# Second cross attention: one 128-row product of six pieces per head pair in place of three 64-row products, keys and queries laid out through DRAM

## The chip, the cores and the metric

The kernel runs on one core of one Trainium2 chip. The metric is the device time of one execution in microseconds (us); lower is better. TensorE (PE) multiplies matrices, VectorE (DVE), ScalarE (ACT) and GpSimd (POOL) work on tiles in SBUF and PSUM, and SyncE (SP) issues the transfers, which 16 DMA engines carry out. Each engine works through its own list in order and waits on semaphores.

## What is computed

The program is a two-layer block over `x` (32 batches x 64 tokens x 128). The change lies in the fourth of its five parts, the second cross attention (layer 1): each batch's 64 queries attend to 1601 context rows, in 16 heads of 8 dimensions, with a mask.

```python
qm = _split_heads(q @ Wq.T + bq)          # 32 x 16 x 64 x 8
km = _split_heads(k @ Wk.T + bk)          # 32 x 16 x 1601 x 8
vm = _split_heads(v @ Wv.T + bv)
scores = jnp.einsum('bnlh,bnph->bnlp', qm, km) / np.sqrt(HEAD_DIM).astype(np.float32)
scores = jnp.where(attention_mask[:, None, None, :], scores, MASK_FILL)
attn = jax.nn.softmax(scores, axis=-1)
out = jnp.einsum('bnlp,bnph->bnlh', attn, vm)   # then merged and @ Wo.T + bo
```

## The kernel before

`cross_attention_1` goes over the 32 batches; the 1601 context rows are 13 chunks of 128 (the last has 65). Precision comes from pieces: a float32 key is written as the sum of three bf16 pieces `k_part[0..2]`, made in turn: ScalarE rounds (`first_part`), GpSimd subtracts (`keys_rest`), ScalarE rounds the rest (`second_part`), GpSimd subtracts again (`keys_last`). Queries are split in the same way on GpSimd.

In `keys[u]` (three buffers) 64 rows hold one head pair: 16 dimensions (two heads of 8) x 4 rows, three of them key pieces and the fourth a row of ones that carries the shift. A half of the array (64 rows) takes one head pair; the two halves work at the same time on two pairs. `exp_scores(b, j)` makes the scores of chunk j of batch b: 4 pairs x 3 query pieces x 2 halves = 24 products of 64x128 weights with 128 columns. `weigh` multiplies exponentials by values, and ScalarE's exponential stands between the two.

SP's `move_keys(x, i)` copies piece i of batch x from `k_part` to its places: four transfers from SBUF to SBUF, each to 32 partitions (every fourth one). Twelve such transfers bring one batch.

Beside `exp_scores` of batch b, the `setup` slots (table `SETUP`: slot 2j and 2j+1 go with chunk j) do the next batches' work: `max` (`pair_scores`: leading pieces only, to find each query's maximum, for batch b+1), `vals` (values of b+1), `keys` (projection of the keys of b+3), `top` (the maximum is turned and put into the shift row, for b+1), `sums`. The first `max` slot of batch b (slot 0) waits in `moved(pe, b + 1)` until all key transfers of batch b+1 have landed. All setup results go through three PSUM banks. VectorE takes the maxima with the mask's fill added (`take_maxima`), and `exp_scores(b, 0)` waits for VectorE's `take_top` of its batch.

Buffers: three `keys`, two `ctxT`, two `vals`, three `prob`. SP loads the context of b+3 after the last `vals` slot of b+1 (slot 9).

Of the kernel before, what the change touches and what calls it, by code (L numbers as in the profile page):

```python
# [981 lines left out]
def first_of_largest(dve, step, score, rank, top, hit, order, picked=None):  # L982
# [13 lines left out]
            "out_stored", "packed_ready", *(f"sorted_loaded{i}" for i in range(len(SLOT_GROUPS))))  # L996
# [12 lines left out]
def moe_top1(nc, io, x_tok, ident, sems):  # L1009
# [4 lines left out]
    with ExitStack() as stack:  # L1014
# [754 lines left out]
def feed_forward(nc, x_tok, ident, t):  # L1769

    NF = FF // P
    with ExitStack() as stack:
# [77 lines left out]
        def _(dve):  # L1850
# [31 lines left out]
SLOTS = 2 * NCH  # L1882

SETUP = {0: ("max", 0), 1: ("vals", 0), 2: ("max", 1), 3: ("sums", 0), 4: ("max", 2), 5: ("vals", 1), 6: ("max", 3),
         7: ("vals", 2), 8: ("max", 4), 9: ("vals", 3), 10: ("max", 5), 12: ("max", 6), 13: ("max", 7), 14: ("max", 8),
         16: ("max", 9), 17: ("keys", 0), 18: ("max", 10), 19: ("keys", 1), 20: ("max", 11), 21: ("keys", 2),
         22: ("max", 12), 23: ("keys", 3), 25: ("top", 0)}
# [14 lines left out]
def setup_turns():  # L1902
# [9 lines left out]
    for b in range(-1, B):  # L1912
        for v in range(SLOTS):
            at = setup_at(b, v)
            if at[0]:
                turn[at], n = n, n + (2 if at[0] == "max" else 1)
# [8 lines left out]
def cross_attention_1(nc, io, x_tok, ident):  # L1925
# [10 lines left out]
    QUERIES = 2 * PAIRS  # L1936
    SCALE = float(np.float32(1.0) / np.sqrt(np.float32(HD)))
    turn = setup_turns()
    with ExitStack() as stack:
        m = Memory(nc, stack, "xa1")  # L1940
        wq, bq = m.sb("wq_pieces", [P, PAIRS, P]), m.sb("bq_pieces", [P, PAIRS])
        bk = m.sb("bk", [P, 1])
        wk, wv, wo = m.sb("wkT", [P, D]), m.sb("wvT", [P, D]), m.sb("woT", [P, D])
        bv, bo = m.sb("bv", [P, D]), m.sb("bo", [P, D])
        own_pair = m.sb("own_pair", [P, 2])
# [3 lines left out]
        q = m.sb("q", [P, PAIRS, NT * P])  # L1949
        ctxT = [m.sb(f"ctxT{u}", [P, N_CTX]) for u in range(2)]  # L1950
        mask_row = [m.sb(f"mask_row{u}", [P, N_CTX], U8) for u in range(2)]
        mask_col = m.sb("mask_col", [P, B, NCH], U8)
        key_fill = m.sb("key_fill", [P, B, NCH])
        fill_row = m.sb("fill_row", [P, N_CTX])
        kf = m.sb("kf", [P, N_CTX])
        k_rest = m.sb("k_rest", [P, N_CTX])
        k_part = [m.sb(f"k_part{i}", [P, N_CTX], BF16) for i in range(3)]
        keys = [m.sb(f"keys{u}", [P, PAIRS, NK], BF16) for u in range(3)]
        vals = [m.sb(f"vals{u}", [P, NCH, 8, 32]) for u in range(2)]
        q_rest = m.sb("q_rest", [P, PAIRS, 2, S])  # L1960
        qb_top = [m.sb(f"qb_top{u}", [P, PAIRS, 2, S], BF16) for u in range(2)]
        qb = [[m.sb(f"qb{u}{i}", [P, PAIRS, 2, S], BF16) for i in range(3)] for u in range(2)]
        prob = [m.sb(f"prob{u}", [P, H * S]) for u in range(3)]
        junk = m.sb("junk", [P, 2, 512])
        tops = m.sb("tops", [P, 2 * PAIRS, len(PIECES)])
        top = m.sb("top", [P, 2 * PAIRS])
        top_hi = m.sb("top_hi", [P, 2 * PAIRS], BF16)
        top_parts = m.sb("top_parts", [P, PAIRS, 2, 64])
# [9 lines left out]
        pool_chain = m.sem("pool_chain")  # L1978
# [7 lines left out]
        key_fill_ready = m.sem("key_fill_ready")  # L1986
# [4 lines left out]
        qb_top_ready = m.sem("qb_top_ready")  # L1991
        qb_rest_ready = m.sem("qb_rest_ready")
# [21 lines left out]

        def emptied(eng, kind, x, i):

            eng.wait_ge(s_free, turn[kind, x, i] + (2 if kind == "max" else 1))
# [6 lines left out]
        def _(sp):  # L2024
            def load_consts():
                for dst, src in ((wq[:, :, :], "L1_xattn_WqT3"), (bq[:, :], "L1_xattn_bq3"), (wv[:, :], "L1_xattn_WvT"),
                                 (wo[:, :], "L1_xattn_WoT"), (own_pair[:, :], "own_pair"), (mask_col[:, :, :], "mask_col")):
                    sp.dma_start(dst, io[src]).then_inc(consts, 16)
                load_row(sp, bv[:, :], io["L1_xattn_bv"], consts)
                load_row(sp, bo[:, :], io["L1_xattn_bo"], consts)  # L2030
# [19 lines left out]
            for u in range(3):  # L2050
                sp.dma_start(flat(keys[u][3::4, :, :]).bitcast(F32), io["ones_row"][0:1, :].broadcast_to([P // 4, PAIRS * NK // 2])).then_inc(presets, 16)
            for u in range(2):
                sp.dma_start(vals[u][:, :, :, :].rearrange("p j k d -> p (j k d)"),
                             io["vals_row"][0:1, :].broadcast_to([P, NCH * 8 * 32])).then_inc(presets, 16)
            load(1)
            sp.wait_ge(presets, N_PRESETS)
            for i in range(3):
                move_keys(0, i)
            for i in range(3):
                move_keys(1, i)  # L2060
            for b in range(-1, B):
                if 2 <= b + 2 < B:
                    move_keys(b + 2, 0)
                if b + 3 < B:
                    load(b + 3)
                for i in (1, 2):
                    if 2 <= b + 2 < B:
                        move_keys(b + 2, i)

        @block.gpsimd  # L2070
        def _(pool):
            step = Chain(pool, pool_chain)
            pool.memset(top_parts[:, :, :, :], 0.0).then_inc(parts_cleared, 1)
            pool.wait_ge(consts, 16 * N_CONSTS)

            def keys_rest(x):
                pool.wait_ge(part_ready[0], x + 1)
                pool.tensor_tensor(k_rest[:, :], kf[:, :], k_part[0][:, :], ALU.subtract).then_inc(rest_ready, 1)  # L2078

            def keys_last(x):  # L2080
                pool.wait_ge(part_ready[1], x + 1)
                moved(pool, x - 1)
                pool.tensor_tensor(k_part[2][:, :], k_rest[:, :], k_part[1][:, :], ALU.subtract).then_inc(part_ready[2], 1)  # L2083

            def in_block(dst, x):
                return pool.tensor_tensor(dst, q[:, :, x * S:(x + 1) * S].unsqueeze(2).broadcast_to([P, PAIRS, 2, S]),
# [206 lines left out]
        def _(act):  # L2293
# [13 lines left out]
            for k in range(QUERIES):  # L2307
# [4 lines left out]
                if k == 0:  # L2312
                    second_part(0)
# [244 lines left out]
```

## Time and profile before

| | |
|---|---|
| time, median of 3 runs | 1814.92 us (1809.66 to 1819.16) |
| the profiled execution's own time | 1824.18 us |
| its span | 1822.3 us |
| PE busy | 1527.7 us, 84% of the span |
| DVE busy | 1224.4 us, 67% |
| ACT busy | 784.1 us, 43% |
| POOL busy | 537.2 us, 29% |
| the second cross attention's batches | about 684 to 1590 us |

Times are those of one profiled execution, whose own time is 1.9 us above its span. A busy share is an average over five parts with different limits, so what the changed part is worth is read from its own stretch, 684 to 1590 us, and there from one batch.

### The profile page before, as it was taken

How to read it: one execution, taken by the hardware profiler on the slowest of the kernel's cores; microseconds unless marked ns; L12 is line 12 of the kernel's file. 1: busy time of each engine (PE TensorE's matmuls, PEld its weight loads, DVE VectorE, ACT ScalarE, POOL GpSimd, SP SyncE). 2: the span in 40 equal slices, each digit the busy share in tenths (PEclk: the TensorE clock that was granted, in tenths of full speed). 3: DMA queues.
4: the chain of work that ended last, by engine and by line, in shares of the span. 5: the costliest groups of instructions: out<-in, count | busy, mean ns of one | idle time of the engine just before them, and what ended most of it. 6: DMA issues, size and time to landing. Idle time of an engine off the chain costs nothing. (4 is left out here: it accounts for less than half of the span.)

```text
span 1822.3 us, 55595 instructions
## 1 busy us (share of the span) xinstructions
PE 1527.7 (84%) x23067; PEld 1055.0 (58%) x23067; DVE 1224.4 (67%) x3859; ACT 784.1 (43%) x1082; POOL 537.2 (29%) x344
## 2 busy tenths in 40 slices
PE   5887676987769369999999999999999999858637
PEld 3555454654545227667676666767667676634427
DVE  4455474678843658788888888888888878456413
ACT  2233212233333226555665655656565565511214
POOL 0001000014411136354453534445353444000044
PEclk8899886998869789999999999999999999979669
DMA  7797002000000412121222212122131211000275
GB/s 282 270 340 294 14 1 65 0 1 1 0 1 0 171 67 96 59 102 62 93 81 74 99 59 98 61 93 91 64 102 60 94 65 68 3 10 1 72 252 185
DMA packets 62821, 161.66 MB, mean 89 GB/s; under 512 B 12914, under 2 KB 33045, under 8 KB 62240
## 3 DMA queue, kind: packets, MB, share of 16 engines
q1 hardware_dynamic: 61088, 155.23, 24.2%
q8 instruction: 170, 2.79, 0.6%
q0 software_dynamic: 1504, 3.17, 0.5%
q14 instruction: 59, 0.48, 0.1%
HBM read 112.80 MB, written 6.66 MB: 66 GB/s over the span
## 5 line engine op out<-in xcount | busy, mean ns | idle before, releaser
L2324 ACT ACTIVATE xa_prob<-xa_ps_e,xa_key_fill 128x1024 f32<-128x1024 f32 (+1 forms) x416 | 458.5, 1113 | 366.4 <-PE xa_ps_e L2201 364.4
L2361 DVE CUSTOM_DVE_ANT_0 xa_junk<-xa_ps_s,xa_fill_row 128x512 f32<-128x512 f32 x768 | 490.4, 688 | 72.0 <-PE xa_ps_s L2163 33.8
L2201 PE MATMUL xa_ps_e<-xa_qb,xa_keys 64*128 64x128 bf16 x9984 | 349.3, 217 | 9.0 <-DVE xa_qb L2385 8.3
L2201 PEld LDWEIGHTS xa_ps_e<-xa_qb,xa_keys 64*128 64x128 bf16 x9984 | 289.6, 95 | 115.1 <-issue 52.3
L2214 PE MATMUL xa_ps_o<-xa_prob,xa_vals 128*32 128x192 f32 (+1 forms) x3328 | 203.9, 333 | 0.5 <-ACT xa_prob L2324 0.4
L2163 PE MATMUL xa_ps_s<-xa_keys,xa_qb_top 64*128 64x512 bf16 x768 | 148.0, 382 | 22.5 <-DVE xa_tops L2361 11.6
L2078 POOL TENSOR_TENSOR xa_k_rest<-xa_kf,xa_k_part 128x1601 f32<-128x1601 f32 x32 | 103.5, 3234 | 180.7 <-ACT xa_k_part L2300 180.7
L2142 PE MATMUL xa_ps_s<-xa_ctxT,xa_wkT 128*128 128x512 f32 (+1 forms) x256 | 123.1, 570 | 28.7 <-DMA xa_ctxT<-in_ctxT 28.7
L2108 POOL TENSOR_SCALAR xa_fill_row<-xa_mask_row 128x1601 f32<-128x1601 uint8 x32 | 48.9, 1529 | 311.1 <-DVE xa_top_parts L2378 298.4
L2347 DVE SCALAR_TENSOR_TENSOR xa_kf<-xa_ps_s,xa_bk,xa_mask_row 128x512 f32<-128x512 f32 (+1 forms) x128 | 80.6, 632 | 68.5 <-PE xa_ps_s L2142 68.2
L2148 PE MATMUL xa_ps_s<-xa_wvT,xa_ctxT 128*128 128x128 f32 (+1 forms) x832 | 124.6, 289 | 0.0
L2217 PEld LDWEIGHTS xa_ps_o<-xa_prob,xa_vals 128*32 128x32 f32 (+1 forms) x3328 | 108.4, 110 | 26.8
L2217 PE MATMUL xa_ps_o<-xa_prob,xa_vals 128*32 128x64 f32 (+1 forms) x3328 | 122.6, 219 | 0.0
L2148 PEld LDWEIGHTS xa_ps_s<-xa_wvT,xa_ctxT 128*128 128x128 f32 (+1 forms) x832 | 99.0, 187 | 22.3 <-DVE xa_vals L2396 8.4
L2083 POOL TENSOR_TENSOR xa_k_part<-xa_k_rest,xa_k_part 128x1601 bf16<-128x1601 f32 x32 | 104.1, 3253 | 22.1 <-issue 14.5
L2214 PEld LDWEIGHTS xa_ps_o<-xa_prob,xa_vals 128*32 128x32 f32 (+1 forms) x3328 | 70.9, 109 | 47.5 <-issue 31.5
L443 ACT ACTIVATE xa_prob<-xa_ps_s,xa_shift 128x512 f32<-128x512 f32 x64 | 37.2, 593 | 103.9 <-DVE xa_shift L474 103.9
L2395 DVE COPY xa_vals<-xa_ps_s 128x384 f32<-128x384 f32 (+1 forms) x128 | 61.3, 479 | 24.1 <-PE xa_ps_s L2148 22.0
L1545 POOL TENSOR_TENSOR attn_keys<-attn_kT,ffn_own 128x2048 f32<-128x2048 f32 x4 | 23.0, 5748 | 179.7 <-DVE attn_kT L1723 179.7
L325 PE MATMUL xa_ps_s<-xa_ctxT,xa_fold 128*64 128x512 f32 (+1 forms) x256 | 57.5, 599 | 19.0 <-DMA xa_ctxT<-in_ctxT_by_chunk 13.8
L2142 PEld LDWEIGHTS xa_ps_s<-xa_ctxT,xa_wkT 128*128 128x128 f32 x256 | 40.4, 194 | 51.5 <-issue 26.9
L2163 PEld LDWEIGHTS xa_ps_s<-xa_keys,xa_qb_top 64*128 64x128 bf16 x768 | 37.2, 93 | 50.1 <-DVE xa_tops L2361 44.5
(354 smaller groups left out, 2404.3 us busy)
## 6 DMA issues: line engine op xcount, KB each, us to landing
xa_keys<-xa_k_part SPq DMA_DIRECT2D x384, 100.1 KB, 2.5
xa_ctxT<-in_ctxT_by_chunk SPq DMA_DIRECT2D x16, 1601.0 KB, 9.8
xa_ctxT<-in_ctxT SPq DMA_DIRECT2D x32, 800.5 KB, 4.8
xa_ctx<-in_ctx SPq DMA_DIRECT2D x32, 768.0 KB
moe_weights<-in_L_ffn_w SPq DMA_DIRECT2D x23, 578.0 KB, 5.6
xa_mask_row<-in_mask_row SPq DMA_DIRECT2D x32, 200.1 KB, 5.3
xa_vals<-in_vals_row SPq DMA_DIRECT2D x2, 1664.0 KB, 11.7
moe_sorted_x<-moe_empty_row SPq DMA_DIRECT2D x1, 2967.0 KB
```

The costliest lines, as they stand in the source:

```text
L2078: pool.tensor_tensor(k_rest[:, :], kf[:, :], k_part[0][:, :], ALU.subtract).then_inc(rest_ready, 1)
L2083: pool.tensor_tensor(k_part[2][:, :], k_rest[:, :], k_part[1][:, :], ALU.subtract).then_inc(part_ready[2], 1)
L2142: pe.matmul(out[:, 0:w], wk[:, :], ctxT[x % 2][:, c:c + w], start=True, stop=True).then_inc(s_full, 1)
L2148: last = pe.matmul(out[0:r, (j % 4) * D:(j % 4 + 1) * D], ctxT[x % 2][:, j * P:j * P + r], wv[:, :], start=True, stop=True)
L2163: pe.matmul(ps_s[:, (k + t) % BANKS, 0:w], flat(qb_top[x % 2][rows, a, :, :]), keys[x % 3][rows, a, c:c + w], start=True, stop=True).then_ ...
L2201: last = pe.matmul(ps_e[0:r, k % 2, t, a * P:(a + 1) * P], keys[b % 3][rows, a, j * P:j * P + r], flat(qb[b % 2][i][rows, a, :, :]), start ...
L2214: pe.matmul(ps_o[32 * k:32 * k + 32, 0:3 * S], vals[b % 2][0:r, j, k, :], p[0:r, 3 * S * k:3 * S * (k + 1)], start=(j == 0), stop=(j == NC ...
L2217: last = pe.matmul(ps_o[32 * k:32 * k + 32, 3 * S:4 * S], vals[b % 2][0:r, j, 4 + k, :], p[0:r, (A_HEADS + k) * S:(A_HEADS + k + 1) * S], ...
L2324: act.activation(prob[u % 3][0:r, :], flat(ps_e[0:r, k % 2, :, :]), ACT.Exp, bias=key_fill[0:r, b, j:j + 1], scale=SCALE).then_inc(e_free, 1)
L2347: dve.scalar_tensor_tensor(out=kf[:, c:c + w], in0=src[:, 0:w], scalar=bk[:, 0:1], in1=mask_row[x % 2][:, c:c + w], op0=ALU.add, op1=ALU.m ...
L2361: dve.tensor_tensor_reduce(spare[:, 0:w], src[:, 0:w], fill_row[:, c:c + w], 1.0, -3.0e38, ALU.add, ALU.max, tops[:, PAIRS * t + a, piece: ...
L2395: dve.tensor_copy(dst[:, :, 0:4, 0:3 * HD], src[:, :, 0:cut].rearrange("p j (k d) -> p j k d", k=4))
```

## The change

The 128 rows of `keys[u]` now belong to one head pair (8 pairs, so the buffer has `2 * PAIRS` of them). Rows 0 to 47 and 80 to 127 are six groups of 16 dimensions: leading key piece at 0, 80 and 112, second at 16 and 96, third at 32. The queries' rows beside them hold query pieces 0, 0, 0, 1, 1, 2, so one product sums six piece products. Rows 48 to 79 carry the mask's fill (48 and 65) and the shift (64). `exp_scores` is 8 products of 128x128 weights in place of 24. The maxima use rows 0 to 63 for one pair and 64 to 127 (with `q_low`) for the other; since the fill is in the product, VectorE only reduces.

A piece goes out to DRAM (`store_key`, one transfer) and comes back once per group (`load_key`): six loads to 16 partitions each. The fill goes the same way to two single partitions (`load_fill`). Query pieces are made once by ScalarE and VectorE, stored, and loaded for two batches (`load_queries`); GpSimd only spreads them (`expand_queries`, two operations in place of five). `first_part` stands ahead of a batch's chunks and `second_part` behind the third (before: behind the second and the fifth). `top` is slot 24, not 25. Semaphores of the last part's weights are allocated further out.

```diff
+        PLACES = ((0, 80, 112), (16, 96), (32,))
+        MOVES = 16 * (sum(map(len, PLACES)) + 2)
+        FILL_ROWS = (48, 65)
+        SHIFT_ROW = 64
...
-            def move_keys(x, i):
+            def store_key(x, i):
+                if i == 0:
+                    moved(sp, x - 2)
+                sp.wait_ge(part_ready[i], x + 1)
+                sp.dma_start(kd[x % 2, i], k_part[i][:, :]).then_inc(keys_stored[i], 16)
+
+            def load_key(x, i):
                 if i == 0:
                     scored(sp, x - 3)
-                sp.wait_ge(part_ready[i], x + 1)
-                for a in range(PAIRS):
-                    sp.dma_start(keys[x % 3][i::4, a, 0:N_CTX], k_part[i][a::PAIRS, :]).then_inc(keys_moved[x % 2], 16)
+                stored(sp, x, i)
+                for at in PLACES[i]:
+                    sp.dma_start(keys[x % 3][at:at + 16, :, :], kd[x % 2, i].rearrange("(r a) n -> r a n", a=2 * PAIRS)).then_inc(keys_moved[x % 2], 16)
...
+            def load_fill(x):
+                sp.wait_ge(fill_stored, 16 * (x + 1))
+                for at in FILL_ROWS:
+                    sp.dma_start(keys[x % 3][at:at + 1, :, :], fd[x % 2:x % 2 + 1, :, :]).then_inc(keys_moved[x % 2], 16)
...
             for b in range(-1, B):
-                if 2 <= b + 2 < B:
-                    move_keys(b + 2, 0)
+                x = b + 2
+                if b >= 0 and b % 2 == 0 and x < B:
+                    load_queries(x // 2)
+                if 2 <= x < B:
+                    store_key(x, 0)
+                    load_key(x, 0)
+                    store_fill(x)
+                    store_key(x, 1)
                 if b + 3 < B:
                     load(b + 3)
-                for i in (1, 2):
-                    if 2 <= b + 2 < B:
-                        move_keys(b + 2, i)
+                if 2 <= x < B:
+                    load_key(x, 1)
+                    store_key(x, 2)
+                    load_key(x, 2)
+                    load_fill(x)
...
-                pe.wait_ge(e_free, k - 1)
-                for a in range(PAIRS):
-                    for i in range(3):
-                        for t in range(2):
-                            rows = slice(64 * t, 64 * t + 64)
-                            last = pe.matmul(ps_e[0:r, k % 2, t, a * P:(a + 1) * P], keys[b % 3][rows, a, j * P:j * P + r],
-                                             flat(qb[b % 2][i][rows, a, :, :]), start=(i == 0), stop=(i == 2))
+                pe.wait_ge(e_free, max(k - 1, QUERIES))
+                for a in range(2 * PAIRS):
+                    last = pe.matmul(ps_e[0:r, k % 2, a // PAIRS, a % PAIRS * P:(a % PAIRS + 1) * P], keys[b % 3][:, a, j * P:j * P + r],
+                                     flat(qb[b % 3][:, a, :, :]), start=True, stop=True)
...
             for b in range(B):
+                if 2 <= b + 2 < B:
+                    first_part(b + 2)
                 for j in range(NCH):
...
-                    if j == 1 and 2 <= b + 2 < B:
-                        first_part(b + 2)
-                    if j == 4 and 2 <= b + 2 < B:
+                    if j == 2 and 2 <= b + 2 < B:
                         second_part(b + 2)
...
-                        dve.tensor_tensor_reduce(spare[:, 0:w], src[:, 0:w], fill_row[:, c:c + w], 1.0, -3.0e38, ALU.add, ALU.max,
-                                                 tops[:, PAIRS * t + a, piece:piece + 1]).then_inc(s_free, 1)
+                        dve.tensor_reduce(tops[:, PAIRS * t + a, piece:piece + 1], src[:, 0:PIECES[piece][1]], X, ALU.max).then_inc(s_free, 1)
```

SP's list for one batch of the loop, before: the context and mask of batch b+3 and the twelve key transfers of batch b+2.

```order
L2036 DMA xa_ctxT<-in_ctxT 128x1601
L2037 DMA xa_mask_row<-in_mask_row 128x1601
L2044 DMA xa_keys<-xa_k_part 32x1601 x12
```

SP's list for one batch of the loop, of the changed kernel (an odd batch; an even one begins with the three loads of query rows below). `xa_keys_by_row`, `xa_fill_by_pair` and `xa_queries_by_row` are the tensors in DRAM.

```order
L2089 DMA xa_q_rows<-xa_queries_by_row 48x8x128
L2091 DMA xa_q_low_rows<-xa_queries_by_row 32x4x128
L2056 DMA xa_keys_by_row<-xa_k_part 128x1602
L2063 DMA xa_keys<-xa_keys_by_row 16x12816 x3
L2068 DMA xa_fill_by_pair<-xa_fill 8x1602
L2056 DMA xa_keys_by_row<-xa_k_part 128x1602
L2049 DMA xa_ctxT<-in_ctxT 128x1601
L2050 DMA xa_mask_row<-in_mask_row 128x1601
L2063 DMA xa_keys<-xa_keys_by_row 16x12816 x2
L2056 DMA xa_keys_by_row<-xa_k_part 128x1602
L2063 DMA xa_keys<-xa_keys_by_row 16x12816
L2073 DMA xa_keys<-xa_fill_by_pair 1x12816 x2
```

Twelve transfers with 32 rows of 1601 elements have become three stores of 128 rows, six loads of 16 rows with 12816 elements each, and two loads to a single row; each load stands behind the store that it reads.

PE's list at the end of a batch, before: scores of the last chunk, two weighings, the turned maxima (`xa_top_parts`), the last weighing, and the next batch's first scores.

```order
L2201 MATMUL xa_ps_e<-xa_qb,xa_keys 65x128 x24
L2214 MATMUL xa_ps_o<-xa_prob,xa_vals 32x192 x4
L2217 MATMUL xa_ps_o<-xa_prob,xa_vals 32x64 x4
L2179 MATMUL xa_ps_s<-all_ident,xa_top_parts 128x128 x4
L2214 MATMUL xa_ps_o<-xa_prob,xa_vals 32x192 x4
L2217 MATMUL xa_ps_o<-xa_prob,xa_vals 32x64 x4
L2201 MATMUL xa_ps_e<-xa_qb,xa_keys 128x128 x24
L2163 MATMUL xa_ps_s<-xa_keys,xa_qb_top 128x512 x2
```

PE's list at the same place, of the changed kernel.

```order
L2260 MATMUL xa_ps_e<-xa_qb,xa_keys 65x128 x8
L2241 MATMUL xa_ps_s<-xa_ident_bf,xa_top_parts 32x128 x8
L2273 MATMUL xa_ps_o<-xa_prob,xa_vals 32x192 x4
L2276 MATMUL xa_ps_o<-xa_prob,xa_vals 32x64 x4
L2260 MATMUL xa_ps_e<-xa_qb,xa_keys 128x128 x8
L2224 MATMUL xa_ps_s<-xa_keys,xa_qb 128x512
L2224 MATMUL xa_ps_s<-xa_keys,xa_q_low 128x512
```

The scores are 8 products where 24 stood, and the turned maxima now stand ahead of all three weighings. The `max` products of the next batch (L2224) still follow the first scores of a batch, and they are where PE waits for that batch's keys.

## Rows read from the trace of the kernel before

**Rows 1.** The page: busy shares; then 40 slices of the span.

```profile
PE 1527.7 (84%) x23067; PEld 1055.0 (58%) x23067; DVE 1224.4 (67%) x3859; ACT 784.1 (43%) x1082; POOL 537.2 (29%) x344
...
PE   5887676987769369999999999999999999858637
DVE  4455474678843658788888888888888878456413
PEclk8899886998869789999999999999999999979669
DMA  7797002000000412121222212122131211000275
```

**Rows 2.** Busy time by stretch: PE, PEld, DVE, ACT, POOL, clock, DMA share, GB/s.

```profile
939.00:1223.00 284.00, 275.75 (x5826) 196.31 (x5822) 230.90 (x820) 168.12 (x149) 129.03 (x80) 1.00 0.24 82
...
1143.50:1171.90 28.40, 27.79 (x582) 19.85 (x586) 23.04 (x84) 17.02 (x15) 12.14 (x9) 1.00 0.24 83
```

**Rows 3.** Instructions of line L2400, one per batch: first and last start.

```profile
L2400 DVE COPY xa_sums<-xa_ps_o x32: 411/415/424, 710.8 to 1589.6; 128x256 f32<-128x256 f32 x32
```

**Rows 4.** Timeline, PE, one group of scores and what follows.

```profile
1152.56 0.67 PEld L2201 LDWEIGHTS xa_ps_e<-xa_qb,xa_keys 64*128 64x128 bf16 x24
1152.57 0.84 PE L2201 MATMUL xa_ps_e<-xa_qb,xa_keys 64*128 64x128 bf16 x24
...
1153.19 0.10 PEld L2163 LDWEIGHTS xa_ps_s<-xa_keys,xa_qb_top 64*128 64x128 bf16 x2
```

**Rows 5.** Timeline at the end of a batch: maxima turned, then the next scores.

```profile
1142.02 0.66 PE L2179 MATMUL xa_ps_s<-all_ident,xa_top_parts 128*128 128x128 f32 x4
...
1142.77 0.69 DVE L2385 TENSOR_TENSOR xa_qb<-xa_ps_s,xa_qb_top 128x512 bf16<-128x512 f32 x1 [0.61 <-issue]
...
1143.52 0.67 PEld L2201 LDWEIGHTS xa_ps_e<-xa_qb,xa_keys 64*128 64x128 bf16 x24 [0.43 <-DVE xa_qb L2385]
```

**Rows 6.** Timeline, SP and the key pieces of one batch; then the next boundary.

```profile
1147.56 1.53 ACT L2300 ACTIVATE xa_k_part<-xa_kf 128x1601 bf16<-128x1601 f32 x1
...
1149.17 2.91 SPq L2044 DMA_DIRECT2D xa_keys<-xa_k_part  x4
1149.18 3.23 POOL L2078 TENSOR_TENSOR xa_k_rest<-xa_kf,xa_k_part 128x1601 f32<-128x1601 f32 x1 [5.52 <-ACT xa_k_part L2300]
...
1156.08 6.29 SPq L2044 DMA_DIRECT2D xa_keys<-xa_k_part  x8
1156.53 3.26 POOL L2083 TENSOR_TENSOR xa_k_part<-xa_k_rest,xa_k_part 128x1601 bf16<-128x1601 f32 x1
...
1173.37 0.38 PE L2163 MATMUL xa_ps_s<-xa_keys,xa_qb_top 64*128 64x512 bf16 x2
```

**Rows 7.** Transfers by destination and source: count, KB each, median us to landing.

```profile
xa_keys<-xa_k_part SPq DMA_DIRECT2D x384, 100.1 KB, 2.5
xa_ctxT<-in_ctxT SPq DMA_DIRECT2D x32, 800.5 KB, 4.8
xa_mask_row<-in_mask_row SPq DMA_DIRECT2D x32, 200.1 KB, 5.3
xa_vals<-in_vals_row SPq DMA_DIRECT2D x2, 1664.0 KB, 11.7
...
all_ident<-in_ident SPq DMA_DIRECT2D x1, 64.0 KB, 1.9
...
xa_bq<-in_L_xattn_bq SPq DMA_DIRECT2D x1, 0.5 KB, 2.0
```

**Rows 8.** Busy time of the key products' engines in a stretch of transfers.

```profile
1157.00:1160.00 3.00, 1.94 (x48) 1.36 (x48) 1.00 0.90 308
```

**Rows 9.** Timeline, SP: first key transfers; then ScalarE's exponentials by line.

```profile
633.26 39.56 SPq L2044 DMA_DIRECT2D xa_keys<-xa_k_part  x24
...
L2324 ACT ACTIVATE xa_prob<-xa_ps_e,xa_key_fill x416: 1097/1114/1122, 684.5 to 1587.7; 128x1024 f32<-128x1024 f32 x128, 65x1024 f32<-65x1024 f32 x11
```

**Rows 10.** Timeline, VectorE: two maxima, one behind the other.

```profile
1151.58 0.69 DVE L2361 CUSTOM_DVE_ANT_0 xa_junk<-xa_ps_s,xa_fill_row 128x512 f32<-128x512 f32 x1 [0.23 <-PE xa_ps_s L2163]
1152.20 0.08 DVE L2361 DVE_READ_ACCUMULATOR2_ANT xa_tops<- 128x1 f32 x1
1152.20 0.69 DVE L2361 CUSTOM_DVE_ANT_0 xa_junk<-xa_ps_s,xa_fill_row 128x512 f32<-128x512 f32 x1
```

More of the change, by code:

```diff
@@ L1915, in setup_turns @@
             if at[0]:
-                turn[at], n = n, n + (2 if at[0] == "max" else 1)
+                turn[at], n = n, n + (2 if at[0] in ("max", "top") else 1)
     turn["sums", B - 1, 0], n = n, n + 1
@@ L2013, in moved, with stored @@
                 eng.wait_ge(keys_moved[x % 2], MOVES * (x // 2 + 1))
+        def stored(eng, x, i):
+            need(eng, keys_stored[i], 16 * (x + 1))
         def emptied(eng, kind, x, i):
-            eng.wait_ge(s_free, turn[kind, x, i] + (2 if kind == "max" else 1))
+            eng.wait_ge(s_free, turn[kind, x, i] + (2 if kind in ("max", "top") else 1))
         def scored(eng, b):
@@ new lines, in store_fill, with store_queries @@
+            def store_fill(x):
+                moved(sp, x - 2)
+                sp.wait_ge(fill_ready, x + 1)
+                sp.dma_start(fd[x % 2], fill[:, :]).then_inc(fill_stored, 16)
+            def load_fill(x):
+                sp.wait_ge(fill_stored, 16 * (x + 1))
+                for at in FILL_ROWS:
+                    sp.dma_start(keys[x % 3][at:at + 1, :, :], fd[x % 2:x % 2 + 1, :, :]).then_inc(keys_moved[x % 2], 16)
+            def store_queries(g):
+                some = Q_GROUPS[g]
+                sp.wait_ge(e_free, g + 1)
+                for slot in range(3):
+                    sp.dma_start(qd[slot, :, some], q_part[0][:, some]).then_inc(q_stored[g], 16)
+                sp.wait_ge(q_parts_ready, g + 1)
+                for slot, i in ((3, 1), (4, 1), (5, 2)):
+                    sp.dma_start(qd[slot, :, some], q_part[i][:, some]).then_inc(q_stored[g], 16)
@@ L2052, in _ @@
+            store_key(0, 0)
+            sp.wait_ge(presets, 16 * 3)
+            load_key(0, 0)
+            store_key(0, 1)
+            load(1)
+            load_key(0, 1)
+            store_queries(0)
+            store_fill(0)
+            store_key(0, 2)
+            load_key(0, 2)
+            load_fill(0)
+            load_queries(0)
+            for u in (1, 2):
+                preset_keys(u)
             for u in range(2):
                 sp.dma_start(vals[u][:, :, :, :].rearrange("p j k d -> p (j k d)"),
-                             io["vals_row"][0:1, :].broadcast_to([P, NCH * 8 * 32])).then_inc(presets, 16)
@@ L2074, in _ @@
+            pool.memset(zero[:, :], 0.0).then_inc(parts_cleared, 1)
+            pool.memset(fill[:, N_CTX:NK], 0.0).then_inc(parts_cleared, 1)
+            for part in k_part:
+                pool.memset(part[:, N_CTX:NK], 0.0).then_inc(parts_cleared, 1)
             pool.wait_ge(consts, 16 * N_CONSTS)
@@ L2126, in _ @@
+            for x in range(B):
+                keys_rest(x)
+                fill_masked(x)
+                keys_last(x)
+                expand_queries(x)
+                pool.wait_ge(q_ready, 2 * (x + 1))
+                if x == 2:
                     pool.wait_ge(nm.ready, NT)
@@ L2176, in turn_top @@
                 pe.wait_ge(top_ready, x + 1)
-                out = bank(turn["top", x, 0])
-                for a in range(PAIRS):
-                    last = pe.transpose(out[:, a * P:(a + 1) * P], top_parts[:, a, :, :].rearrange("p t i -> p (t i)"), ident[:, :])
-                last.then_inc(s_full, 1)
+                k = turn["top", x, 0]
+                bank(k + 1)
+                for t in range(2):
+                    for a in range(PAIRS):
+                        last = pe.matmul(ps_s[SHIFT_ROW:SHIFT_ROW + 32, (k + t) % BANKS, a * P:(a + 1) * P], top_parts[:, PAIRS * t + a, :],
+                                         ident_bf[:, :], start=True, stop=True)
+                    last.then_inc(s_full, 1)
             def turn_sums(x):
```

299 lines of the change are left out of this document (140 added, 159 removed).

## The prediction

> **What bounds it now.** I read the page first: its slices show where the second cross attention lies and that PE is at nine tenths there, VectorE at eight, the transfers at one or two [rows 1]. Then the stretches: in a long piece of that part PE is busy 275.75 of 284 us at full clock (1.00, the 2.4 GHz level), VectorE 230.90, ScalarE 168.12, GpSimd 129.03, the DMA engines 0.24 [rows 2]. So PE sets the pace. VectorE's one copy per batch gives the period: (1589.6 - 710.8) / 31 = 28.35 us, and 32 of them are 907 us, half of the program [rows 3]. Last I read the timeline of one batch for what changes. The key transfers are not near the path: in the batch that starts at 1143.5 the first piece is rounded at 1147.56, SP has issued the last transfer at 1162.4, it lands 2.5 us later, and the products that need these keys stand at 1173.37. About 8 us are spare, and the time from first rounding to last landing is about 17 us [rows 6, 7].
>
> **PE's own saving.** A group of 24 score products takes 0.63 us (1152.56 to 1153.19): each half of the array runs a product in 52.5 ns, with its weight load in the shadow [rows 4]. If a 128-row product does the same, 8 take 0.42 us: 0.21 saved x 13 = 2.7 us a batch. The TensorE page of the Trainium skill ("Back-to-back issue gap") gives about 81 ns for a pair of load and product at 128 columns in a sustained stream. By it 8 are 0.65 us and the saving is gone; rows 4 show 12 steps in 0.63 us, so on this chip and program the trace is the quicker one, though only for 64-row weights. From rows alone the upper bound is that each load is fully exposed, 105 ns a product, 0.84 us, 2.7 us lost. I take 52.5, since loads are already hidden behind a product of the same rows.
>
> At a batch's end PE waits 0.43 us for `take_top` and some 0.2 more around the turned maxima [rows 5]. `top` one slot earlier puts two more weighings over it, so about 0.6 us goes, even with `take_top` as two copies of one partition (512 elements each, at most 0.69 each by the row of the same width). PE alone would need 28.35 - 2.7 - 0.6 = 25.0 us. VectorE's maxima keep their width and spacing (0.62 us [rows 10]); 23.04 us of 28.4 is its busy time, eight small maxima become two, so it stays at about 22.5, just under. ScalarE stays at 17 us, GpSimd near 12 (five operations of 512 elements become one of 1024 and one of half the rows). These are no bound.
>
> **The transfers.** Before, a batch moved 12 x 100.1 KB and 1.0 MB of context and mask. Now it stores 3 x 400.5 KB and loads 6 x 400.5 KB, each load to only 16 partitions, 25 KB in each. No row shows such a load, so both ends from rows:
> - Below: only bytes count. The engines moved 308 GB/s at a busy share of 0.90, so 342 GB/s when full [rows 8]. 410 thousand bytes are 1.2 us.
> - Above: the pace per partition of a context load. 800.5 KB land in 4.8 us, of which 2.0 is the time of a load of almost nothing; 2.8 us for 6.3 KB per partition makes 11 us for 25 KB [rows 7].
> - Nearest row: the key move. 3.1 KB in each of 32 partitions lands in 2.5 us, 0.5 above the small loads. A partition now gets eight times that: 8 x 0.5 = 4.0 us [rows 7].
>
> I take 4.0: same tile, same engine queue, and a destination of few partitions, where the number of destination rows, not the engines, should limit. The SBUF page of the Trainium skill ("Door 1: The DMA port swizzle") has 104 GB/s measured for partitions 0 to 15, because they reach only 4 of 16 ports. By it a load would be 3.9 us and the period about half a us shorter than below; no run here shows it yet.
>
> They can't overlap much: all are issued by SP into one queue, and each load waits for its store. I lay out one batch from the moment that PE gets the last keys of the batch before. Store of piece 0: 1.2. It must have landed before the load goes: 2.0. Three loads: 12.0. Store of piece 1: 1.2 (ready long before: third exponential, `second_part` of 1.5, done after some 9 us). Context and mask, 1.02 MB: 3.0, which covers the landing of that store. Two loads: 8.0. Store of piece 2: 1.2, its landing 2.0, one load 4.0. Two fill loads: the same bytes per partition, but 25 KB in all; between 0.1 (bytes) and 4 (the pace above), taken as 1.0 each since one partition has its way to itself: 2.0. Query rows, 230 KB in pieces of 256 bytes every second batch: 0.5. Sum 37.1 us, against PE's 25.0: **PE waits about 12 us in each batch, in the first `max` slot**, with weighings and exponentials queued behind it. `first_part` of the next keys stands ahead of that wait, so store 0 is ready; nothing else shortens the ring. The clock may fall to the 1.2 GHz level in those waits; the work after them up to `second_part` lies under 12 us of loads, so that costs nothing.
>
> **The sum.** Keys are waited for from batch 0 to batch 30, so 30 periods of 37.1 = 1113, and two last batches of 25 = 50. The start: first key transfer at 633.26, first exponential at 684.5 [rows 9]. Two sets of keys one behind the other (37.1 less context and queries, plus one landing: 35.6 us each), two presets (4 each), value presets (3.4 MB at 342 GB/s, 10) and 3.1 MB of query stores (9) make 98 us; some 6 of it lie in the waits for landings of the first set, so the second set lands at about 633 + 92 = 725: 40 us more. 1113 + 50 + 40 - 907 = +296 us. Against the profiled 1824.18 that is 2120; this execution lies 9 above the median, so **the median goes from 1815 to about 2110 us**. The likeliest case's own range: loads of 3.3 us (period 32.9, no start loss) give 1815 + 987 + 50 - 907 = 1945; 4.5 us (40.1) gives 1815 + 1203 + 50 + 40 - 907 = 2201.
>
> **The rivals.**
> - *Transfers stay hidden, PE sets the pace: faster.* If only bytes count, a load takes 1.2 us and the ring is 37.1 - 6 x 2.8 = 20 us, under 25. Then 32 x 3.3 = 107 us less, some 10 more at the start: 1718. For it: the DMA share is only 0.24 now [rows 2], and the present moves to 32 partitions reach nearly full rate [rows 8]. Against: those go to partitions spread over all 128. It decides below 2.6 us a load, where the ring equals 28.35. Chance 0.13.
> - *Hidden, and the product's load is exposed.* As above, but no PE saving: about 1790 with only the wait at the end gone, or 1880 at 105 ns. Chance 0.05 (of it 0.03 faster).
> - *Loads to different partitions partly overlap*, at 2.7 to 3.2 us each: ring 29 to 32, 1850 to 1930. Chance 0.12, nearly all slower.
> - *The likeliest, ring of 33 to 40 us:* 0.70.
>
> A measurement of this kernel can tell about 0.5% (9 us) from no change. Faster 0.16, same 0.03, slower 0.81. The range goes from 1800, just above the fast rival, to 2200.
>
> **What would show it.** Right: landings of about 4 us and more for the 16-partition loads; SP's waits on its own stores; PE idle in front of L2224 for keys, some 10 us a batch; a DMA share above 0.8; period of `copy_sums` 33 to 40 us. The score group itself should be near 0.45 us and VectorE's maxima unchanged. Wrong: loads that land in 2.5 to 3.5 us, PE still at nine tenths. The step most likely to fail is the 4.0 us per load, six times in the sum: each 0.5 us is 3 us a batch, 90 us in all.

## The result

The changed kernel takes 2027.76 us (median of 4 runs, 2021.14 to 2034.24) against 1817.04 before (4 runs; 1814.92 above is the median of three of them): ratio 1.1159, interval 1.1117 to 1.1202. It is slower by 211 us. The forecast was 2110, with a range of 1800 to 2200; the sign and the place of the main wait were right, the size was overstated by 40% (295 us more against 211). The kernel before was measured again beside each of the experiments below and had 1818.8 to 1819.4, so their times can be set against 2027.76 to within a few us.

The page after, with the rows that answer to [rows 1]: PE has fallen from nine to seven or eight tenths in the middle of the program, and the transfers have risen to eight.

```profile
span 2019.3 us, 40519 instructions
...
PE 1496.0 (74%) x16515; PEld 1024.5 (51%) x16515; DVE 1223.2 (61%) x2617; ACT 786.3 (39%) x1078; POOL 471.8 (23%) x253
...
PE   5888569887753268788788878787878778857637
...
DMA  7992010000009768887878888888888787300255
```

The stretch and the copy of the sums, against [rows 2] and [rows 3]. Columns of the first: start and end, length, busy time of PE, PEld, DVE, ACT, POOL, clock, DMA share, GB/s.

```profile
1000.00:1300.00 300.00, 239.75 (x3448) 167.07 (x3436) 204.57 (x393) 152.64 (x133) 95.51 (x44) 0.93 0.82 145
```

The copy of the sums, once a batch, from its first to its last time:

```profile
L2446 DVE COPY xa_sums<-xa_ps_o x32: 423/424/426, 752.4 to 1787.2; 128x256 f32<-128x256 f32 x32
```

PE is busy 240 of 300 us where it had 276 of 284. The period is (1787.2 - 752.4) / 31 = 33.4 us, 5.0 more than 28.35: 156 us over 31 intervals. (The last interval has no next batch beside it and is 16.8 us long; the other 30 have 33.9 on average.) The first batch ends 42 us later (752.4 against 710.8), the rest of the program is unchanged, and that makes the 197 us between the two spans.

Who waits for whom in all of the execution (total, times, longest):

```profile
PEld xa_ps_s L2224 <- DMA xa_keys<-xa_fill_by_pair: 120.5, 30, 7.1
...
PE xa_ps_s L2203 <- DMA xa_ctxT<-in_ctxT: 81.1, 12, 32.9
```

PE waits for the last of the keys' transfers 30 times, 4.0 us on average, at the first `max` slot, as forecast. Not forecast is the second row: the projection of the keys (slot 17) waits for its context. 33 of its 81 us are one wait at the start, and 26 lie ahead of 700 us; between 700 and 1800 us the other nine come to 22 us, so that in this kernel it is the smaller of the two. One whole batch on SP's list and the first product that gets its keys, before and after it:

```profile
1167.25 0.39 PE L2224 MATMUL xa_ps_s<-xa_keys,xa_qb 64*128 64x512 bf16 x1 [3.78 <-DMA xa_keys<-xa_fill_by_pair]
...
1201.34 0.39 PE L2224 MATMUL xa_ps_s<-xa_keys,xa_qb 64*128 64x512 bf16 x1 [3.68 <-DMA xa_keys<-xa_fill_by_pair]
```

```profile
1168.32 1.23 SPq L2063 DMA_DIRECT2D xa_keys<-xa_keys_by_row  x3
1169.65 0.27 SPq L2068 DMA_DIRECT2D xa_fill_by_pair<-xa_fill  x1
1174.13 0.34 SPq L2056 DMA_DIRECT2D xa_keys_by_row<-xa_k_part  x1
1178.14 0.36 SPq L2049 DMA_DIRECT2D xa_ctxT<-in_ctxT  x1
1178.54 0.43 SPq L2050 DMA_DIRECT2D xa_mask_row<-in_mask_row  x1
1182.97 0.79 SPq L2063 DMA_DIRECT2D xa_keys<-xa_keys_by_row  x2
1183.80 0.42 SPq L2056 DMA_DIRECT2D xa_keys_by_row<-xa_k_part  x1
1193.70 0.30 SPq L2063 DMA_DIRECT2D xa_keys<-xa_keys_by_row  x1
1194.05 0.57 SPq L2073 DMA_DIRECT2D xa_keys<-xa_fill_by_pair  x2
```

From keys to keys in this batch: 10.9 us until the context load is issued (SP waits there for the values of slot 9, PE's own work), 4.8 until the store of piece 1 has landed and its loads go, 10.7 for these, the store of piece 2 and its landing, 7.6 for the last load and the fills. Sum 34.1 us.

How long a load takes is seen in narrow stretches, since the trace books the bytes of a 25 KB row at one point (hence busy shares above 1). Behind the issue of the three loads at 1168.32, one burst of about 410 KB for each (same columns as above):

```profile
1169.00:1170.00 1.00, 1.00 (x11) 0.80 (x9) 0.75 (x2) 0.00 (x0) 0.00 (x0) 0.50 2.79 410
...
1171.00:1172.00 1.00, 1.00 (x14) 0.47 (x14) 0.92 (x3) 0.61 (x2) 0.00 (x0) 0.70 0.89 103
1172.00:1173.00 1.00, 1.00 (x33) 0.81 (x26) 1.00 (x2) 1.00 (x2) 0.00 (x0) 1.00 2.67 308
...
1175.00:1176.00 1.00, 1.00 (x12) 0.99 (x12) 1.00 (x2) 0.63 (x1) 1.00 (x1) 1.00 3.33 359
...
1179.00:1180.00 1.00, 0.77 (x13) 0.37 (x10) 1.00 (x2) 1.00 (x2) 0.92 (x2) 1.00 0.66 77
```

The bursts begin at 1169, near 1172 and at 1175, and the store behind them at 1179: about 3.4 us a load (the two of piece 1 about 3.0), 120 to 135 GB/s. The clock column shows the half level (0.50, 1.2 GHz) for some 3 us behind this wait.

### The profile page after: what moved, and what is told of

The parts are those of the page before. It is cut to its first block and busy times, and to the rows that moved or that the text cites. A ratio compares the mean times of both kernels' runs of the same rounds, so it can differ in the third digit from the quotient of the medians.

```text
span 2019.3 us, 40519 instructions
## 1 busy us (share of the span) xinstructions
PE 1496.0 (74%) x16515; PEld 1024.5 (51%) x16515; DVE 1223.2 (61%) x2617; ACT 786.3 (39%) x1078; POOL 471.8 (23%) x253
## 5 line engine op out<-in xcount | busy, mean ns | idle before, releaser
L2380 ACT ACTIVATE xa_prob<-xa_ps_e,xa_zero 128x1024 f32<-128x1024 f32 (+1 forms) x416 | 458.2, 1114 | 522.0 <-PE xa_ps_e L2260 520.6
L2416 DVE TENSOR_REDUCE xa_tops<-xa_ps_s 128x1 f32<-128x512 f32 x768 | 486.1, 684 | 217.9 <-PE xa_ps_s L2224 214.3
L2224 PE MATMUL xa_ps_s<-xa_keys,xa_qb 64*128 64x512 bf16 x384 | 165.2, 430 | 167.7 <-DMA xa_keys<-xa_fill_by_pair 115.4
L2260 PE MATMUL xa_ps_e<-xa_qb,xa_keys 128*128 128x128 bf16 (+1 forms) x3328 | 279.5, 232 | 9.8 <-issue 7.0
L2260 PEld LDWEIGHTS xa_ps_e<-xa_qb,xa_keys 128*128 128x128 bf16 (+1 forms) x3328 | 227.0, 106 | 84.5 <-issue 70.9
L2224 PE MATMUL xa_ps_s<-xa_keys,xa_q_low 64*128 64x512 bf16 x384 | 165.3, 430 | 2.6 <-issue 2.6
L2224 PEld LDWEIGHTS xa_ps_s<-xa_keys,xa_qb 64*128 64x128 bf16 x384 | 36.1, 94 | 225.2 <-DMA xa_keys<-xa_fill_by_pair 120.5
L2276 PEld LDWEIGHTS xa_ps_o<-xa_prob,xa_vals 128*32 128x32 f32 (+1 forms) x3328 | 127.6, 111 | 28.9 <-issue 6.3
L2273 PEld LDWEIGHTS xa_ps_o<-xa_prob,xa_vals 128*32 128x32 f32 (+1 forms) x3328 | 88.9, 110 | 51.0 <-issue 39.0
L2350 ACT ACTIVATE xa_k_part<-xa_kf 128x1601 bf16<-128x1601 f32 x32 | 49.0, 1530 | 67.9 <-DVE xa_kf L2401 67.9
L2177 POOL TENSOR_TENSOR xa_qb<-xa_q_rows,xa_own 128x1024 bf16<-128x1024 bf16 x32 | 60.6, 1893 | 32.5 <-DMA xa_q_low_rows<-xa_queries_by_row 32.5
```

The source lines that it names most:

```text
L2224: pe.matmul(ps_s[:, (k + t) % BANKS, 0:n], flat(queries[rows, a, :, :]), keys[x % 3][rows, first + a, c:c + n], start=True, stop=True).the ...
L2260: last = pe.matmul(ps_e[0:r, k % 2, a // PAIRS, a % PAIRS * P:(a % PAIRS + 1) * P], keys[b % 3][:, a, j * P:j * P + r], flat(qb[b % 3][:, ...
L2273: pe.matmul(ps_o[32 * k:32 * k + 32, 0:3 * S], vals[b % 2][0:r, j, k, :], p[0:r, 3 * S * k:3 * S * (k + 1)], start=(j == 0), stop=(j == NC ...
L2276: last = pe.matmul(ps_o[32 * k:32 * k + 32, 3 * S:4 * S], vals[b % 2][0:r, j, 4 + k, :], p[0:r, (A_HEADS + k) * S:(A_HEADS + k + 1) * S], ...
L2380: act.activation(prob[u % 3][0:r, :], flat(ps_e[0:r, k % 2, :, :]), ACT.Exp, bias=zero[0:r, 0:1], scale=SCALE).then_inc(e_free, 1)
L2416: dve.tensor_reduce(tops[:, PAIRS * t + a, piece:piece + 1], src[:, 0:PIECES[piece][1]], X, ALU.max).then_inc(s_free, 1)
```

## The experiments

**What limits a load: the place of its partitions.** Each load went to every fourth partition of a half instead of 16 neighbours, the query rows and constants with it.

```diff
-        PLACES = ((0, 80, 112), (16, 96), (32,))
+        PLACES = ((1, 65, 67), (2, 66), (3,))
-        SPECIAL = slice(48, 80)
-        FILL_ROWS = (48, 65)
+        SPECIAL = slice(0, P, 4)
+        FILL_ROWS = (0, 68)
...
-                    sp.dma_start(keys[x % 3][at:at + 16, :, :], kd[x % 2, i].rearrange("(r a) n -> r a n", a=2 * PAIRS)).then_inc(keys_moved[x % 2], 16)
+                    sp.dma_start(keys[x % 3][at:at + 61:4, :, :], kd[x % 2, i].rearrange("(r a) n -> r a n", a=2 * PAIRS)).then_inc(keys_moved[x % 2], 16)
...
```

> Same six key loads per batch, the same 16 rows and 25 KB a row; only the partitions change: each load goes to every fourth partition of a half (1, 5, 9, ... 61) in place of 16 neighbours (query loads are eight instead of three, same bytes). Theory A, place of the partitions: the loads of the changed kernel are spaced 3.75 us because 16 neighbours share a few ways into SBUF; by the Trainium skill's SBUF page (Door 1) they reach 4 ports and the spread ones 8. Then a load takes 1.9 us, the period falls from 33.4 to PE's own 25 to 27, and the time to about 1760 to 1820. Theory B, pace per partition (my prediction's reason): a partition takes 25 KB in about 4 us wherever it lies; no change, 2028 within 15. Theory C, the issue and landing waits of one-by-one transfers set the ring: no change either.

Measured: 1809.85 us, ratio to the kernel before 0.9936 (0.991 to 0.9963): 218 us less than the changed kernel, for the same number of key loads, rows and bytes. The stretches behind the issue of three loads (1159.19) of this kernel:

```profile
1160.00:1161.00 1.00, 1.00 (x32) 0.84 (x21) 1.00 (x2) 1.00 (x2) 0.00 (x0) 1.00 1.58 410
...
1162.00:1163.00 1.00, 0.92 (x9) 0.58 (x7) 0.99 (x3) 0.79 (x1) 1.00 (x1) 1.00 1.72 385
1163.00:1164.00 1.00, 1.00 (x15) 0.94 (x13) 1.00 (x3) 0.33 (x1) 1.00 (x1) 1.00 0.62 128
1164.00:1165.00 1.00, 1.00 (x26) 0.63 (x27) 0.99 (x3) 0.78 (x1) 1.00 (x1) 1.00 1.33 273
```

Three bursts, 1.9 us apart, 216 GB/s. Theory A holds and B, the reason that I had given for 4 us, falls: 25 KB in a partition go almost twice as fast when the 16 partitions lie apart. The period is (1578.6 - 736.0) / 31 = 27.2 us.

```profile
L2447 DVE COPY xa_sums<-xa_ps_o x32: 424/425/426, 736.0 to 1578.6; 128x256 f32<-128x256 f32 x32
```

**A load of piece 0 left out.** In this run and the others that leave a load out, the rows that it filled are set once at the start.

```diff
-        PLACES = ((0, 80, 112), (16, 96), (32,))
+        PLACES = ((0, 80), (16, 96), (32,))
```

> The third load of the leading key piece (rows 112 to 127) is left out; those rows hold ones for good, so the smallest term of the scores is wrong. One load of six is gone. Theories A and B: 3.75 us off the ring in each of 30 batches, 33.4 to 29.7, 105 to 115 us less (about 1915). If a load costs only its bytes (1.2 us): 36 us less (1992). If the landing waits set the ring: under 15 us.

Measured: 2017.43 us, 10 less. Both theories of what a load costs had 105 to 115, so this load alone did not shorten the path. By its number the third theory, landing waits with under 15, was met; two runs further below decide between it and a second path. The SP list shows what became of the load's time: the loads go at 1167.04, the store of piece 1 at 1173.27 lands while SP stands in the wait for the values, and the loads of piece 1 follow the context at once instead of 4.8 us later.

```profile
1165.63 0.60 PE L2225 MATMUL xa_ps_s<-xa_keys,xa_qb 64*128 64x512 bf16 x1 [4.92 <-DMA xa_keys<-xa_fill_by_pair]
```

```profile
1167.04 0.77 SPq L2063 DMA_DIRECT2D xa_keys<-xa_keys_by_row  x2
...
1173.27 0.34 SPq L2056 DMA_DIRECT2D xa_keys_by_row<-xa_k_part  x1
1177.60 0.36 SPq L2049 DMA_DIRECT2D xa_ctxT<-in_ctxT  x1
1177.99 0.56 SPq L2050 DMA_DIRECT2D xa_mask_row<-in_mask_row  x1
1178.60 0.89 SPq L2063 DMA_DIRECT2D xa_keys<-xa_keys_by_row  x2
1179.53 0.42 SPq L2056 DMA_DIRECT2D xa_keys_by_row<-xa_k_part  x1
1191.97 0.30 SPq L2063 DMA_DIRECT2D xa_keys<-xa_keys_by_row  x1
```

The context now stands ahead of them in the queue with all of its time. Counted from the product that gets its keys (1165.63 here, 1167.25 in the changed kernel), the last load goes 26.3 us later here and 26.5 there: of the 3.4 us of the missing load nearly nothing is left.

**The fills in a gap.** `load_fill(x)` ahead of `load_key(x, 2)`.

```diff
                     store_key(x, 2)
+                    load_fill(x)
                     load_key(x, 2)
-                    load_fill(x)
```

> The two single-partition fill loads stand ahead of the last key load, in the gap in which that load waits for its store to land. Theory: a fill load costs about 1 us, two of them 2, and the gap of the store's landing is 1 to 2 us, so 1 to 2 us a batch go: 30 to 60 us less (about 1970 to 2000). Rival: the engines are busy in that gap (fills only move), within 10 us of 2028.

Measured: 1999.24 us, 29 less, 1 us a batch: the low end of what was expected. PE now waits for the context more than for the keys, from 1000 to 1300 us:

```profile
PEld xa_ps_s L2203 <- DMA xa_ctxT<-in_ctxT: 34.6, 8, 7.6
```

So the 29 us are what could be gained before another wait took over, and not the price of the fills.

**The context behind the loads of piece 1, with five loads.**

```diff
                     store_key(x, 1)
+                    load_key(x, 1)
                 if b + 3 < B:
                     load(b + 3)
                 if 2 <= x < B:
-                    load_key(x, 1)
```

> Five loads as in the run before (rows 112 to 127 hold ones, the smallest term of the scores is wrong), and the context load of batch b+3 issued behind the two loads of piece 1 instead of ahead. Theory D: the missing load brought 1% of nothing because SP then stood in the wait for the values (slot 9, some 12 us after PE gets its keys) with the engines idle and the loads of piece 1 queued behind it. Then the order brings back about one load, 3 to 3.5 us in each of 30 batches: 2017 to about 1915. Rival: the ring is set elsewhere (landings, the last load and the fills); within 15 us of 2017.

Measured: 2088.57 us, 71 more instead of 100 less. Theory D missed a second deadline: the context loaded in batch b is projected in slot 17 of the same batch. PE waits for it, from 1000 to 1300 us:

```profile
PEld xa_ps_s L2204 <- DMA xa_ctxT<-in_ctxT: 68.5, 9, 9.2
```

7.6 us each time. The gap on SP's list was real, but the context could not be moved out of the way to use it.

**The fills ahead of the context, with the spread placement.**

```diff
                     store_key(x, 1)
+                    load_fill(x)
                 if b + 3 < B:
                     load(b + 3)
                 if 2 <= x < B:
                     load_key(x, 1)
                     store_key(x, 2)
                     load_key(x, 2)
-                    load_fill(x)
```

> The spread placement, and the two fill loads ahead of the context load instead of at the end of a batch's list. In the spread run PE still waits 1 to 2 us in front of the first max slot of each batch for the fills. Theory: PE's own pace is under that; period 27.2 to about 25.5, 40 to 50 us less (1810 to about 1765). Rival: PE and VectorE set 27 us already, within 10 us of 1810.

Measured: 1852.55 us, 43 more than the spread run instead of 45 less: the same deadline again, hit by much smaller transfers. SP waits for the store of the fill first. The fills go at 1185.87 and the context behind them, 9.4 us after the loads of piece 0 in this batch, where it went 6.7 us after them in the batch of the spread run above; PE waits for it at slot 17.

```profile
1192.54 2.08 PE L2204 MATMUL xa_ps_s<-xa_ctxT,xa_wkT 128*128 128x512 f32 x2 [3.94 <-DMA xa_ctxT<-in_ctxT]
```

**The same with an earlier context at the start.**

```diff
             for i in range(3):
                 store_key(1, i)
                 load_key(1, i)
+                if i == 1:
+                    load(2)
...
-                if b + 3 < B:
+                if 3 <= b + 3 < B:
                     load(b + 3)
```

> As the run above, and at the start the context of batch 2 is loaded in the middle of the key pieces of batch 1 instead of behind them. In the spread run PE waits some 24 us for it before the first exponential, which stands at 711 us against 684 in the kernel before. Theory: 10 to 15 us less than the run above (about 1752). Rival: PE then waits for the value presets and the keys of batch 1 instead; no gain.

Measured: 1842.26 us, 10 less than the run above, the low end of what was expected; the absolute figure was off, as that run's was.

**A load of piece 1 left out.**

```diff
-        PLACES = ((0, 80, 112), (16, 96), (32,))
+        PLACES = ((0, 80, 112), (16,), (32,))
```

> The changed kernel with five key loads again, but the one left out is the second load of piece 1 (rows 96 to 111 hold zeros, so the product of the two second pieces is missing), which stands behind the context load; the run that left out a load of piece 0, ahead of the context, gained 10 us. Theory E: a batch's path goes from PE getting its keys over PE's own work up to the values (slot 9), the context load that waits for them, and then every transfer behind it; the loads of piece 0 lie beside PE's work. Then this load is on the path: 3 to 3.5 us in each of 30 batches, 2028 to about 1925. Rival F: landings and semaphores set the ring and loads hide in them: about 2015, as before. Rival G, the sum of my prediction (every load on the path): the same 1925 here, but then the run before should have had it too.

Measured: 1979.79 us, 48 less: five times the effect of the load ahead of the context, half of the 105 expected. Rival F, under which this load would have hidden too (about 2015), falls. From 1000 to 1300 us PE no longer waits for fills in any row of note, but for the context:

```profile
PEld xa_ps_s L2204 <- DMA xa_ctxT<-in_ctxT: 26.3, 8, 5.9
```

So theory E is right up to 1.6 us a batch, and there another wait takes over. That its chain is first key part, store, three loads, context, projection is tested by the next run.

**Both left out.**

```diff
-        PLACES = ((0, 80, 112), (16, 96), (32,))
+        PLACES = ((0, 80), (16,), (32,))
```

> The changed kernel without the third load of piece 0 and the second load of piece 1 (rows 96 to 127 hold zeros: the two smallest terms of the scores are missing). Theory H, two rings: one goes from PE getting its keys over the values (slot 9), the context load and the transfers behind it to the fills; the other from the first key part over the loads of piece 0 and the context load to the projection of slot 17. Leaving out a load of piece 0 alone (10 us) shortened only the second, leaving out one of piece 1 alone (48 us) only the first, until the second took over (PE then waited for the context). Then both together give more than their sum of 58 us: 80 to 110, about 1930. Rival: the two effects only add, 1970.

Measured: 1891.29 us, 137 less where the single ones gave 10 and 48. More than the sum, and more than the 80 to 110 expected. The copies of the sums, of the runs without a load of piece 0, without one of piece 1 and without both, leave the start out of the comparison:

```profile
L2447 DVE COPY xa_sums<-xa_ps_o x32: 423/425/426, 748.6 to 1778.8; 128x256 f32<-128x256 f32 x32
L2447 DVE COPY xa_sums<-xa_ps_o x32: 424/425/426, 768.9 to 1750.5; 128x256 f32<-128x256 f32 x32
L2447 DVE COPY xa_sums<-xa_ps_o x32: 424/424/426, 749.9 to 1660.2; 128x256 f32<-128x256 f32 x32
```

From the first to the last copy the changed kernel takes 1034.8 us, and these three take 5, 53 and 125 us less. Two chains bound the batch, and each load alone shortened only one of them. Theory H holds; its size was too small. Why is not shown: two loads of 3.4 us in 30 batches would be 204, so the loads do not count in full, and the clock, which is 0.96 from 1000 to 1300 us against 0.93, may have a share. In that stretch the waits for fills are down to 1.9 us each, and none for the context is among the large ones:

```profile
PEld xa_ps_s L2225 <- DMA xa_keys<-xa_fill_by_pair: 16.9, 9, 2.7
```

**The pieces put together.** Spread placement, fills in the gap behind the context, context of batch 2 early.

```diff
-        PLACES = ((0, 80, 112), (16, 96), (32,))
+        PLACES = ((1, 65, 67), (2, 66), (3,))
...
+                if i == 1:
+                    load(2)
...
                     store_key(x, 2)
+                    load_fill(x)
                     load_key(x, 2)
-                    load_fill(x)
...
```

> The spread placement, the fill loads ahead of the last key load (in its store's landing gap, behind the context and not ahead of it), and the context of batch 2 loaded earlier at the start. Theory: fills ahead of the context cost 42 us because the context has its own deadline (slot 17); in the gap they cost nothing and take 1 to 2 us a batch off the wait at the first max slot, as they took 29 us off the changed kernel; the start gives 10. So 1810 to about 1770 (1760 to 1785), 2 to 3% under the kernel before. Rival: the wait only moves to the last key load, within 10 us of 1800.

Measured: 1772.38 us, ratio to the kernel before 0.9748 (0.9718 to 0.9779): the fastest version, 2.5% under the kernel before. From 1000 to 1300 us no wait for keys or context is left among the large ones (one of 0.9 us for the context), and PE runs at the full clock:

```profile
1000.00:1300.00 300.00, 280.50 (x4349) 197.51 (x4350) 257.99 (x502) 192.92 (x169) 121.51 (x57) 1.00 0.68 187
```

```profile
L2449 DVE COPY xa_sums<-xa_ps_o x32: 424/425/426, 723.7 to 1535.5; 128x256 f32<-128x256 f32 x32
```

The period is 26.2 us, 2.15 under that of the kernel before: what the change's work on PE saves once the transfers are out of the way, the score products and the earlier `top` together; they were not measured apart. Against the spread run the copies show 31 us less in the loop and 12 at the start.

**What a product costs.** In that version the first four of eight products were made twice.

```diff
-                for a in range(2 * PAIRS):
+                for a in (0, 0, 1, 1, 2, 2, 3, 3, 4, 5, 6, 7):
```

> The fastest version so far (spread placement, fills in the gap, context of batch 2 early) with four of the eight score products of a chunk made twice: 12 of 128 rows. Theory: PE sets the pace there and a product of 128 rows costs 53 to 55 ns in the middle of a group (the eighth of a us lost lies at the entry of a group, where the first load isn't pulled ahead): 4 x 54 ns x 13 x 32 = 90 us more, about 1862. Rival: the weight load is exposed, 67 to 81 ns a product: 112 to 135 us, 1885 to 1907. Rival: VectorE sets the pace there, less than 50.

Measured: 1814.3 us, 42 more. Groups of weight loads, of 8 in the version above and of 12 here:

```profile
1145.80 0.45 PEld L2263 LDWEIGHTS xa_ps_e<-xa_qb,xa_keys 128*128 128x128 bf16 x8
```

```profile
1154.84 0.67 PEld L2263 LDWEIGHTS xa_ps_e<-xa_qb,xa_keys 128*128 128x128 bf16 x12 [0.23 <-issue]
```

The stretch of this version:

```profile
1000.00:1300.00 300.00, 297.98 (x4745) 221.24 (x4747) 246.79 (x477) 187.21 (x163) 119.61 (x55) 1.00 0.67 179
```

Four more take 0.22 us, 55 ns each, as expected, so the weight load is not exposed. The time was not: 42 us are less than half of the 90, and by the number the third theory, VectorE with under 50, was met. PE was idle for 19.5 of 300 us before and is for 2 now: 2.8 us of work were added to a batch and the period grew by 1.35, so half of the work went into PE's small waits. The largest of these in the version above are for VectorE's maxima (9.7 of the 19.5 us). VectorE itself was busy for 258 of 300 us there, so it does not set the pace alone either: the two engines wait for each other in turn, and with twelve products PE sets it.

## Why the prediction was right, and where it was not

- **PE pace before, keys hidden before, the wait's new place:** right. PE waits at the first `max` slot, 30 times.
- **A load of 4.0 us:** 3.0 to 3.4 measured, which lies in the range that the prediction named among its signs of being wrong (2.5 to 3.5 us, though with PE still at nine tenths, which it was not). The size was near by luck, for the reason was wrong: not the pace of a partition, but which partitions are written together (e1, 218 us). The Trainium skill's SBUF page ("Door 1: The DMA port swizzle") says that 16 neighbours reach 4 of 16 ports and has 104 GB/s for them; by its map of ports every fourth partition of a half reaches 8. The trace agrees in kind: 120 to 135 against 216 GB/s. I had cited the page for a price and kept another mechanism; taken as a mechanism it would have said that the loss hangs on one index.
- **The sum of 37.1 us, every transfer in one ring:** this is the step that failed. It put the three loads of piece 0 with store and landing (15.2 us) on the path. They lie beside PE's own way to the values, 10.9 us in the trace; leaving one out gave 10 us instead of 110. The ring is 10.9 + 4.8 + 10.7 + 7.6 = 34.1 in the batch shown, and 33.9 on average of the batches that wait for keys, against 37.1. Term by term in the batch shown: 10.9 against 15.2; 4.8 against 4.2 for context and store of piece 1; 10.7 against 11.2 for two loads and the store of piece 2 with its landing; 7.6 against 6.0 for the last load and the fills; and no 0.5 for the query rows. That the total came so near is in part luck: the two ways are about equally long (behind the three loads the store of piece 1 begins to move at 1179, and the context is issued at 1178.14), so the prediction's own serial sum with loads of 3.3 us, 32.9, looks right although cutting one load from it changes nearly nothing.
- **Context and mask, "3.0, which covers the landing":** about right as a time, wrong as a role. The context has its own deadline, slot 17, and its own start, slot 9. Two reorderings that I expected to gain 100 and 45 us lost 71 and 43.
- **PE waits 12 us in each batch:** 4.0 at the keys. The rest of the difference between 33.4 and the 26.2 of the fastest version shows as waits for the context (22 us in all from 700 to 1800 us) and as work at the half clock around most of the waits (mean clock 0.93 from 1000 to 1300 us). "That costs nothing" failed with the ring: since PE's way to the values is on the path, slower products there are too. How many of the us are the clock's alone was not measured.
- **PE alone needs 25.0:** the fastest version has 26.2, but there PE is idle 6.5% of the time, so its work is 24.5 us a batch, where it was 27.5 of 28.35 before. The saving of 3.3 us of work was about right (3.0); what was missed is that PE's idle time grows from 0.8 to 1.7 us a batch, above all in waits for VectorE, which was taken as "just under". The group itself saved less than the 0.21 us of the sum. In the kernel before, the group of [rows 4] has its first product at 1152.57; the first of the next line, and the two in the fastest version:

```profile
1153.25 0.38 PE L2163 MATMUL xa_ps_s<-xa_keys,xa_qb_top 64*128 64x512 bf16 x2
```

```profile
1152.18 0.61 PE L2263 MATMUL xa_ps_e<-xa_qb,xa_keys 128*128 128x128 bf16 x8
1152.72 0.39 PE L2227 MATMUL xa_ps_s<-xa_keys,xa_qb 64*128 64x512 bf16 x1
```

  From first product to first product that is 0.68 and 0.54 us: 0.14 less. The 0.63 of [rows 4] is counted between weight loads. One product more costs 55 ns against the 52.5 taken, and 8 of them leave 0.1 us for the entry of the group. For the "Back-to-back issue gap" of the Trainium skill's page "TensorE: Matmul & The Clock Gate", about 81 ns for a pair, the trace shows 55 ns inside a group; the measurement decides.
- **The fills at 1.0 each:** open. Moving both out of the way gave 1 us a batch, until the wait for the context took over.
- **VectorE unchanged:** 684 against 688 ns for a maximum; right.
- **40 us at the start:** 42, though by a way that I had not named in full: PE waits 33 us for the context of batch 2, which stands behind all of batch 1's keys in SP's list.
- **The rival on the other side,** hidden transfers below 2.6 us a load: e1 made it real. At 1.9 us the kernel is 0.6% under the kernel before (1809.85), at 27.2 us a batch, and not at the rival's 1718: PE still waits about 1 us a batch for the fills, and the start is 25 us longer instead of 10 shorter.

## What to carry to other kernels

A load's price depends on which partitions it fills: count the rows that share a way in, before the bytes, and interleave groups of rows where the contraction allows any order. In a ring of transfers and engine work, list every wait's earliest and latest time; a transfer beside another chain costs nothing until that chain is cut, and one that is moved may miss a deadline of its own. When leaving out one thing gives little, leave out the partner too before calling it free.

## What the runs showed of the hardware

- 16 rows of 25 KB from DRAM to 16 neighbouring partitions: 3.0 to 3.4 us (changed kernel); to every fourth one of 64: 1.9 us (e1).
- A product of 128x128 bf16 weights with 128 columns, with its own weight load, costs 55 ns inside a group (0.67 us for 12 loads, 0.45 for 8); from a group's first product to the next line's, 8 of them take 0.54 us, and 24 of 64 rows on alternating halves 0.68.
- Two waits of 3.7 and 3.8 us on PE (to 1201.34 and 1167.25 in the changed kernel) were each followed by some 3 us at the 1.2 GHz level. It is no rule of this trace: one of 3.05 us, to 1575.81, was followed by none, and in the waits of over 5 us the level fell before the wait's end.
